# Routed experts: sorted token rows that carry their number, in place of lists of token numbers

## The edit

The token rows themselves are scattered to their expert's place in a DRAM tensor `sorted`, each 144 floats wide: 128 of the token and 16 copies of its number. The store to `xn_tok`, the lists, their load and the matmul that chose from them are gone. The place from which a tile reads is computed on VectorE from the counts. When a tile's rows are there, VectorE takes the token numbers from column 128 for the scatter of the result; rows past the end of an expert's tokens are sent to unused places. A tile's buffer is refilled only when its numbers have been taken. `sorted` is cleared once, by 64 DMAs in the first part of the program, during the scan. The diff, cut to its core (`spare` and `row_no` are tables of numbers made once on GpSimd):

```diff
+        zero_row, zeroed, cleared = sb("zero_row", [P, NT, WIDE]), S.count("k_zero_row"), S.dma("k_rows_cleared", E * TILES // NT)
...
-            weave((LM - NJ, M["sync"](eng)))
+            weave((LM - NJ, M["sync"](eng)), (LM, clear(eng)))
...
+            eng.wait_ge(cleared.sem, cleared.at(E * TILES // NT - 1))
+        def clear(eng):
+            eng.wait_ge(zeroed.sem, zeroed.at(0))
+            for k in range(E * TILES // NT):
+                eng.dma_start(sorted_rows[k * SEQ:(k + 1) * SEQ, :].rearrange("(p k) d -> p k d", k=NT), zero_row[:]).then_inc(cleared.sem, 16)
+                for _ in range(3):
+                    yield
...
+WIDE = D + 16
...
-            for s in range(NSEQ):
-                eng.wait_ge(pa.sem, pa.at(s, "xn"))
-                eng.dma_start(tokens(xn_tok, s), xn[s % 4][:]).then_inc(xn_st[s % 4].sem, 16)
-            eng.wait_ge(listed.sem, listed.at(TILES - 1))
-            eng.dma_start(rows[:], lists[:, :].rearrange("(c j l) o -> j c (l o)", l=P, j=P)).then_inc(rows_ld.sem, 16)
...
-            eng.wait_ge(spare_st.sem, spare_st.at(0))
             for s in range(NSEQ):
                 eng.wait_ge(pd.sem, pd.at(s, "slot"))
-                for t in range(s * NT, s * NT + NT):
-                    eng.indirect_dma_start(lists[:, :], bass.IndirectOffsetOnAxis(slot[:, t:t + 1], 0), K["ids"][:, t:t + 1], None).then_inc(listed.sem, 16)
-            if first:
-                eng.wait_ge(zero_st.sem, zero_st.at(0))
+                for k in range(NT):
+                    t = s * NT + k
+                    eng.indirect_dma_start(sorted_rows[:, :], bass.IndirectOffsetOnAxis(slot[:, t:t + 1], 0), xn[s % 4][:, k, :], None).then_inc(sent[s % 4].sem, 16)
             for q in range(4):
-                eng.wait_ge(xn_st[q].sem, xn_st[q].at(NSEQ // 4 - 1))
+                eng.wait_ge(sent[q].sem, sent[q].at(TILES // 4 - 1))
             eng.wait_ge(rt.sem, rt.at(0, "source"))
             for h in range(-R, RT + 2):
                 if h + R < RT:
                     if h >= 0:
                         eng.wait_ge(t_T.sem, t_T.at(h))
-                    eng.indirect_dma_start(xg[h % R][:], None, xn_tok[:, :], bass.IndirectOffsetOnAxis(source[:, h + R:h + R + 1], 0)).then_inc(xg_ld[h % R].sem, 16)
+                        eng.wait_ge(into_d.sem, into_d.at(h))
+                    eng.indirect_dma_start(xg[h % R][:], None, sorted_rows[:, :], bass.IndirectOffsetOnAxis(source[:, h + R:h + R + 1], 0)).then_inc(xg_ld[h % R].sem, 16)
                 if 0 <= h - 2 < RT:
+                    eng.wait_ge(into_d.sem, into_d.at(h - 2))
                     eng.wait_ge(t_yc.sem, t_yc.at(h - 2))
                     eng.indirect_dma_start(yr[:, :], bass.IndirectOffsetOnAxis(into[:, h - 2:h - 1], 0), yb[(h - 2) % R][:], None).then_inc(yb_st[(h - 2) % R].sem, 16)
...
             for k in range(NT):
                 t = s * NT + k
-                x = eng.activation(xn[s % 4][:, k, :], x_all[:, t, :], ACT.Identity, bias=nm[:, t:t + 1], scale=rs[:, t:t + 1])
+                x = eng.activation(xn[s % 4][:, k, 0:D], x_all[:, t, :], ACT.Identity, bias=nm[:, t:t + 1], scale=rs[:, t:t + 1])
             x.then_inc(pa.sem)
+            if s == 0:
+                eng.wait_ge(K["made"].sem, K["made"].at(0, "ids"))
+            eng.copy(xn[s % 4][:, :, D:], K["ids"][:, tokens_at(s), None].to_broadcast([P, NT, WIDE - D])).then_inc(pa.sem)
...
-        def choose(eng):
-            eng.wait_ge(rows_ld.sem, rows_ld.at(0))
-            eng.wait_ge(rt.sem, rt.at(0, "s1"))
-            YB.wait(eng)
-            for c in range(2):
-                x = eng.matmul(YB.psum[:, 0:RT], rows[:, c, :], sel[:, c, :], start=c == 0, stop=c == 1)
-            x.then_inc(chosen.sem)
-            YB.free = (rt.sem, rt.at(0, "near"))
...
-            eng.tensor_scalar(js[:], js[:], float(2 * P - 1), None, ALU.min).then_inc(rt.sem)
+            eng.tensor_scalar(js[:], js[:], float(E * TILES - 1), None, ALU.min).then_inc(rt.sem)
             eng.wait_ge(rt.sem, rt.at(0, "least"))
-            for c in range(2):
-                eng.tensor_scalar(sel[:, c, :], js[:], K["part"][:, c:c + 1], None, ALU.is_equal).then_inc(rt.sem)
-        def rows_dve(eng):
-            eng.wait_ge(chosen.sem, chosen.at(0))
-            eng.tensor_copy(into[:], YB.psum[:, 0:RT]).then_inc(rt.sem)
-            eng.tensor_scalar(near[:], YB.psum[:, 0:RT], K["last"][:, 0:1], None, ALU.min).then_inc(rt.sem)
-            eng.wait_ge(rt.sem, rt.at(0, "near"))
-            eng.tensor_copy(source[:], near[:]).then_inc(rt.sem)
+            eng.tensor_scalar(js[:], js[:], float(P), K["part"][:, 0:1], ALU.mult, ALU.add).then_inc(rt.sem)
+            eng.wait_ge(rt.sem, rt.at(0, "place"))
+            eng.tensor_copy(source[:], js[:]).then_inc(rt.sem)
+        def own_dve(eng):
+            eng.tensor_tensor(more[:], cnt[:, 1:E], cnt[:, 0:E - 1], ALU.subtract).then_inc(rt.sem)
+            eng.wait_ge(rt.sem, rt.at(0, "step"))
+            eng.scalar_tensor_tensor(more[:], ntl[:, 0:E - 1], float(P), more[:], ALU.mult, ALU.add).then_inc(rt.sem)
+            eng.wait_ge(rt.sem, rt.at(0, "more"))
+            eng.tensor_tensor(te_g[:], te_c[:], more[:, None, :].to_broadcast([P, RT, E - 1]), ALU.mult).then_inc(rt.sem)
+            eng.wait_ge(rt.sem, rt.at(0, "limits"))
+            eng.reduce_sum(own[:], te_g[:], AX.X).then_inc(rt.sem)
+            eng.wait_ge(rt.sem, rt.at(0, "limit"))
+            eng.scalar_tensor_tensor(away[:], own[:], cnt[:, 0:1], K["row_no"][:], ALU.add, ALU.is_le).then_inc(rt.sem)
+            eng.scalar_tensor_tensor(own[:], own[:], cnt[:, 0:1], K["row_no"][:], ALU.add, ALU.is_gt).then_inc(rt.sem)
+            eng.wait_ge(rt.sem, rt.at(0, "away"))
+            eng.tensor_tensor(away[:], away[:], K["spare"][:], ALU.mult).then_inc(rt.sem)
+        def number_of(eng, h):
+            if h == 0:
+                eng.wait_ge(rt.sem, rt.at(0, "spare"))
+            eng.wait_ge(xg_ld[h % R].sem, xg_ld[h % R].at(h // R))
+            eng.scalar_tensor_tensor(into[:, h:h + 1], xg[h % R][:, D:D + 1], own[:, h:h + 1], away[:, h:h + 1], ALU.mult, ALU.add).then_inc(into_d.sem)
...
+                if v == 2 * NSEQ + 3:
+                    own_dve(eng)
...
+                if h < RT:
+                    number_of(eng, h)
...
-        M = dict(xn_tok=nc.dram_tensor("xn_tok", [TOK + P, D], F32, kind="Internal").ap(),
-                 yr=nc.dram_tensor("yr", [TOK + E * TOK, D], F32, kind="Internal").ap(),
-                 lists=nc.dram_tensor("lists", [E * TOK, 1], F32, kind="Internal").ap())
+        M = dict(sorted=nc.dram_tensor("sorted", [E * TOK, WIDE], F32, kind="Internal").ap(),
+                 yr=nc.dram_tensor("yr", [TOK + RT * P, D], F32, kind="Internal").ap())
```

More of the change, by code:

```diff
@@ L824, in mamba, with front @@
     return dict(pe=pe, act=act, dve=dve, sync=sync, pool=pool, sync_weights=sync_weights, x_read=x_read, done=done)
-def front(nc, S, C, bank, lasting, xin, a, f0, K, w1):
+def front(nc, S, C, bank, lasting, xin, a, f0, K, w1, sorted_rows):
     NJ, LM, LB = E * HC, 56, 110
@@ L911, in pool @@
         def pool(eng):
+            eng.memset(zero_row[:], 0.0).then_inc(zeroed.sem)
             weave((-12, A["pool"](eng), pace), (0, split_experts(eng)), (LM - NJ, M["pool"](eng)), (LB - 12, F["pool"](eng)))
@@ L1494, in ffn1_kept @@
              steps128=sb("k_steps128", [P, TILES]), tile_no=sb("k_tile_no", [P, RT]), cap=sb("k_cap", [P, E]), ids=sb("k_ids", [P, TILES]),
-             part=sb("k_part", [P, 2]), last=sb("k_last", [P, 1]))
+             part=sb("k_part", [P, 1]), row_no=sb("k_row_no", [P, RT]), spare=sb("k_spare", [P, RT]))
     K["split"], K["dn_ld"] = S.count("k_weights_split", (E + 1) * NU, ("hi", "lo")), S.dma("k_down_loaded", E + 2)
@@ L1498, in ffn1_kept @@
     K["norms"] = [Norms(S, C, K, at_once) for at_once in (False, True)]
-    K["made"] = S.count("k_tables", 1, ("spare", "tri_f", "mask", "tri", "one_f", "one", "cap", "ids", "s128", "no", "part", "last"))
+    K["made"] = S.count("k_tables", 1, ("tri_f", "mask", "tri", "one_f", "one", "cap", "ids", "s128", "no", "part", "row_no", "spare"))
     made = K["made"]
@@ L1508, in numbers, with pool @@
         eng.iota(out, [[step, out.shape[1]]], base=base, channel_multiplier=across, allow_small_or_imprecise_dtypes=True).then_inc(made.sem)
-    def pool(eng, spare, tri_f):
-        eng.iota(spare[:], [[P * P, 2], [1, P]], base=TOK, channel_multiplier=P, allow_small_or_imprecise_dtypes=True).then_inc(made.sem)
+    def pool(eng, tri_f):
         eng.memset(tri_f[:], 1.0).then_inc(made.sem)
@@ L1524, in pool @@
         numbers(eng, K["part"][:], P, 0, 1)
-        numbers(eng, K["last"][:], 1, TOK, 1)
+        numbers(eng, K["row_no"][:], P, 0, 1)
+        numbers(eng, K["spare"][:], P, TOK, 1)
     K["pool"], K["weights"] = pool, weights
@@ L1535, in ffn1 @@
     EJ, AJ = NE * HC, NSEQ * HC
-    xn_tok, yr, lists = M["xn_tok"], M["yr"], M["lists"]
+    sorted_rows, yr = M["sorted"], M["yr"]
```

(71 more changed lines are left out.)

## The computation

```python
def _L1_ffn_ref(x, w1s, w2s, w3s, W1, W2, W3, Wg):
    xf = x.reshape(-1, C)
    shared = geglu(xf, w1s, w2s, w3s)
    logits = xf @ Wg
    idx = jnp.argmax(logits, axis=-1)
    final = jnp.zeros_like(xf)
    for e in range(N_EXPERTS):
        y = geglu(xf, W1[e], W2[e], W3[e])
        final = final + jnp.where((idx == e)[:, None], y, 0.0)
    return (shared + final).reshape(B, T, C)
...
x = x + 0.5 * _L1_ffn_ref(_layernorm(x, axis=-1), ...)
x = x + _L1_attn_ref(_layernorm(x, axis=-1), ...)
x = x + 0.5 * _L1_ffn_ref(_layernorm(x, axis=-1), ...)
```

## The kernel as it stood

| what | value |
|---|---|
| median of 3 runs | 2053.49 us (2048.67 to 2055.59) |
| the profiled execution | 2043.62 us, its span 2041.9 us |
| mean granted TensorE clock | 0.945 of full speed |
| TensorE matmul busy | 1802.0 us, 88% of the span |
| VectorE, ScalarE, GpSimd busy | 1227.1, 1201.7, 1198.8 us |
| TensorE busy, 1820 to 1864 us (last slots of routing) | 36.89 of 44 us |
| TensorE busy, 1864 to 1880 us | 7.17 of 16 us |
| TensorE busy, 1890 to 2010 us (tiles of the second run) | 111.05 of 120 us |

### One profiled run, no edit

One profiled execution on the slowest core, in us unless ns is written; L12 is line 12 of the kernel. 1 busy time (PEld: TensorE's weight loads), 2 busy tenths in 40 slices (PEclk: granted clock), 3 DMA queues, 4 the chain that ended last, 5 costly groups with the idle time before them and its releaser, 6 DMA issues. The chain is left out here.

```text
span 2041.9 us, 35741 instructions
## 1 busy us (share of the span) xinstructions
PE 1802.0 (88%) x12301; PEld 1557.4 (76%) x12301; DVE 1227.1 (60%) x2840; ACT 1201.7 (59%) x1974; POOL 1198.8 (59%) x1178
## 2 busy tenths in 40 slices
PE   7999988989899899977889968997699999876997
PEld 6877777778778778766679857775599999866876
DVE  2358877777677776788874443332577776443332
ACT  3567777677877768777655432432566666431432
POOL 3157875767668676697976133664455555332564
PEclk9999989999999899998899878998799999887999
DMA  4022221212112122222314040111554553040113
GB/s 136 1 83 75 80 68 59 71 60 81 66 59 78 54 83 63 67 85 74 104 37 140 24 23 15 42 42 56 170 139 126 151 131 109 19 26 12 39 42 100
DMA packets 121050, 147.50 MB, mean 72 GB/s; under 512 B 14189, under 2 KB 65450, under 8 KB 120874
## 3 DMA queue, kind: packets, MB, share of 16 engines
q1 hardware_dynamic: 113706, 134.69, 23.8%
q0 software_dynamic: 7168, 10.53, 1.9%
HBM read 113.88 MB, written 31.29 MB: 71 GB/s over the span
## 5 line engine op out<-in xcount | busy, mean ns | idle before, releaser
L746 POOL TENSOR_TENSOR db<-du_m,bt 128x512 f32<-128x512 f32 x256 | 328.7, 1285 | 176.0 <-DVE bank L751 175.9
L751 DVE TENSOR_TENSOR_SCAN bank<-bank,db 128x512 f32<-128x512 f32 x256 | 312.6, 1221 | 30.0 <-ACT bank L736 29.6
L777 POOL TENSOR_TENSOR y_m<-y_m,ph 128x512 f32<-128x512 f32 x240 | 307.7, 1283 | 0.4 <-DVE ph L766 0.4
L736 ACT ACTIVATE bank<-dt_m,a_neg 128x512 f32<-128x512 f32 x256 | 176.2, 688 | 85.6 <-DVE ph L766 77.4
L766 DVE TENSOR_TENSOR ph<-bank,ct 128x512 f32<-128x512 f32 x240 | 166.0, 692 | 12.4 <-POOL y_m L777 4.4
L1077 POOL TENSOR_TENSOR s_a<-s_a,mx_a 128x768 f32<-128x768 f32 x64 | 94.5, 1477 | 101.5 <-DVE mx_a L1278 101.5
L1309 PE MATMUL bank<-vb_a,pT_a 96*128 96x64 f32 x1024 | 121.5, 272 | 0.2 <-DVE o_a L1320 0.2
L1309 PEld LDWEIGHTS bank<-vb_a,pT_a 96*128 96x128 f32 x1024 | 119.4, 192 | 0.3 <-DVE o_a L1320 0.3
L351 PEld LDWEIGHTS bank<-dn,hf2b 128*128 128x128 f32 x680 | 90.0, 193 | 14.2 <-DVE x_all L411 4.9
L351 PEld LDWEIGHTS bank<-dn,hf0b 128*128 128x128 f32 x688 | 92.3, 196 | 10.9 <-DVE x_all L411 2.8
L351 PEld LDWEIGHTS bank<-dn,hf1b 128*128 128x128 f32 x680 | 92.9, 198 | 8.2
(11 more groups left out here) (440 smaller groups left out, 5015.0 us busy)
## 6 DMA issues: line engine op xcount, KB each, us to landing
bt<-bc_rows SPq DMA_DIRECT2D x128, 256.0 KB, 3.2
ct<-bc_rows SPq DMA_DIRECT2D x128, 256.0 KB, 3.1
k_strips_a<-k_rows SPq DMA_DIRECT2D x32, 256.0 KB, 3.1
q_strips_a<-q_rows SPq DMA_DIRECT2D x32, 256.0 KB, 3.9
q_rows<-q_hi_a SPq DMA_DIRECT2D x16, 256.0 KB, 3.0
q_rows<-q_lo_a SPq DMA_DIRECT2D x16, 256.0 KB, 3.3
k_rows<-k_hi_a SPq DMA_DIRECT2D x16, 256.0 KB, 3.4
k_rows<-k_lo_a SPq DMA_DIRECT2D x16, 256.0 KB, 3.7
```

Source lines behind the costliest of these rows:

```text
L736: eng.activation(DH[J % 2][:], dt[s % 2][:, j % NH, :], ACT.Exp, scale=a_neg[:, j % NH, j // NH:j // NH + 1]).then_inc(da_done.sem)
L746: eng.tensor_tensor(db[J % RD][:], du[s % 2][:, j % NH, :], bt[N % RB][:], ALU.mult).then_inc(db_done.sem)
L751: eng.tensor_tensor_scan(DH[J % 2][:], DH[J % 2][:], db[J % RD][:], 0.0, ALU.mult, ALU.add).then_inc(hs_done.sem)
L777: eng.tensor_tensor(y[s % 2][:, j % NH, :], y[s % 2][:, j % NH, :], ph[J % RP][:], ALU.add).then_inc(ys_done.sem)
```

## A guess before measuring

The prediction took TensorE to bound the expert layer except where its work waits for routing. From 2053.5 us it took 19.6 us (11.2 and 8.4) and added 1.5 us of costs: 2035 us, 8 times in 10 between 2026 and 2046.

## Measured

The edit saved 2.9% of the run time.

The kernel after took 1992.72 us (1989.69 to 1999.33, 4 runs) against 2054.54 us for the kernel before (2048.67 to 2057.89, 4 runs). The ratio is 0.9706, with a 95% interval of 0.9673 to 0.974: 62 us less, where 18 us less had been forecast (2035 us against 2053.5). The profiled execution of before took 2043.62 us, 10.9 us less than its median, that of after 1993.59 us, close to its own. So the two traces differ by only 50.1 us of span, and it is this difference that can be laid out by stage.

What follows compares the result with a forecast made beforehand.

Steps and rivals of the forecast that it cites:

- The step that failed: Expert layer: TensorE bounds it except where its work waits for routing; 19.6 us saved in the two runs together.
- a scatter of 512-byte rows: End of the layer: issued at 2014.35, read at 2016.68, so landed in at most 2.3 us; assumed for 576-byte rows too.
- The wait at the end of routing: Before the first tile: no wait left; 11.2 us saved in the second run, 8.4 us in the first, partly an estimate.
- The costs: Longer VectorE table chain, ScalarE copy per sequence, VectorE operation per tile and clearing writes: 1.5 us charged for all.
- The operation per tile: In the tiles: one VectorE operation each, in an engine that waits there; part of the 1.5 us charged for all.
- The warning that a later release of the buffer would slow the tiles: Tiles: refill two tiles later; if TensorE waits 0.35 us in each of 80, 28 us return, 2063 us; slower: chance 0.05.
- The clearing writes: During the scan: 64 writes of 295 KB on a DMA system with much idle time; part of the 1.5 us charged.

## Review

### Why the prediction was wrong

**The time.** 2035 us was forecast, with a range of 2026 to 2046, and 1992.72 us was measured. The direction was right and the size was not: 62 us instead of 18.

**The step that failed.** The prediction said that TensorE bounds the expert layer except where it waits at the end of routing, so it put the gain in routing itself, the stretch from the first normalised token to the last slot number, at nothing. It read the 12.31 us between the last list scatter and its reader and, beside it, a scatter of 512-byte rows that lands in 2.3 us, and used the difference once, behind the last scatter. But 31 scatters of the same kind had gone before it. Their price was in routing: 86.2 and 89.4 us before, 63.3 us in both runs after, 49.0 us together. In the second run 17.7 of its 26 us were idle time of TensorE and 8.3 us the lower granted clock, 0.77 on the mean instead of 0.90.

**The main cause.** Writes of 4-byte token numbers side by side in DRAM. With the kernel before left as it was, its token stores, list load and choosing matmul included, but with the same 4-byte numbers written 64 bytes apart, the kernel took 1989.66 us (ratio 0.9672 to 2060.2 us for before beside it), about what the whole change gives (1992.72 us, 0.9706), and the scatter landed in 2.1 us and not in 12.3. With 64-byte elements it took 1988.72 us. With the side-by-side numbers put into the kernel after, in place of the rows, it took 2069.59 us. These three runs show that the distance of the places is the cause, not the size of the element, the number of DMAs, the store of the tokens or the list. Spacing also spreads the writes over a region sixteen times as large, and the two were not told apart. (The first two send tiles to fixed places and have no operation per tile: their tile loops take 123 us each and not 129, 12 us less in all. With loops as long as after's they would stand near 2001 us, an estimate; the token stores and the list, which the change also removes, are then worth some 9 us of its 62. By the stages in the traces it is 13 to 16 us: routing took 70.2 and 66.7 us with 64-byte elements and 70.0 and 71.0 us with spaced ones, against 63.3 us twice, and the stretch from there to the first tile's expert 19.9 and 21.6 us, 19.7 and 20.0 us, against 19.3 us twice.)

**How it reaches TensorE.** Only in part shown. During routing the packets of the token stores, in the queue q1, took 93 ns each instead of 28, and one 16 KB packet of the instruction queue q8 took 5.2 us instead of 0.93, though the scatters' own packets show almost no time. VectorE stood 12.63 us ahead of a copy whose inputs were there, TensorE behind it, whose granted clock fell to 0.50. What held VectorE stays open. Late instructions are a guess that the trace does not bear out: from 1794 to 1813 us it has packets of the token stores and of the scatters, and none of an instruction queue. Only at the next stop is one under way, the slow one, from about 1837 to 1842 us, while VectorE and ScalarE stood until 1841.85 and 1841.15; that they waited for it is not shown. With the side-by-side scatters in the kernel after, one path is plain: ScalarE waited 8.0 us for a buffer until its scatter had landed. The Trainium skill, "DMA: Bandwidth & Descriptors", section "Back-pressure in remote DMA", says for another kind of DMA (between the SBUFs of two cores) that stalled writes stall the source engine's other queues too; the token stores' 93 ns in a queue that holds no 4-byte write agree with that here. "Runtime: NRT & Kernel Launch" of the Trainium skill, section "Instruction fetch mechanics", says that an engine refills its instruction memory in blocks of 16 KiB by DMA; the packets of q8 (102 of them, 1.67 MB) agree in size, those of the other instruction queue, q14 (8 KB), do not.

**Nearness and not size.** 4-byte writes 64 bytes apart landed in 2.1 us and side by side in 12.3 us, and 64-byte elements landed in 2.1 us too. So what matters in this range is whether the places written lie near each other. The Trainium skill, "DMA: Bandwidth & Descriptors", section "Specifications", gives 512 bytes as the smallest transfer at full rate, with read-modify-write below. By size alone, the spaced writes should have stayed as slow as those side by side; the measurement decides.

**The wait at the end of routing.** The forecast here was that TensorE's wait behind the last scatter goes, for 8.4 and 11.2 us. It went: the scatter had landed by the time of the first gather, TensorE did not wait ahead of the first tile, and 9.5 and 11.1 us were saved. But the prediction credited this to the list, its load and its matmul being gone, and they were not what held TensorE. With the numbers spaced and all three kept, the choosing matmul started without a wait, and the same stretch fell from 28.8 and 30.4 us to 19.7 and 20.0 us.

**The costs.** 1.5 us were charged for all, and the tiles alone cost 15.6 us. The operation per tile was said to hide in VectorE's idle time. It did not: the tile loops grew from 121.2 and 121.3 to 129.5 and 128.6 us, and with the operation and its waits gone they took 121.6 and 122.0 us, and the kernel 1973.31 us (2 runs, 2044.09 us for before beside them). The warning that a later release of the buffer would slow the tiles named the right loop, but the wrong reason: with the numbers taken two tiles earlier the loops took 127.7 and 131.6 us. The gain missed in routing and the cost missed in the tiles had opposite signs: had the tiles cost nothing, the time would have come out still further below 2035 us. The clearing writes, 18.9 MB in the scan, stayed harmless: the part up to the first run of the layer grew by 2.5 us, of 1149.4, and in three other kernels with the same clearing it took 1146.7, 1148.0 and 1151.6 us, so no cost of theirs is seen.

### What to carry to other kernels

When a small scatter takes far longer to land than other scatters, count how many like it there are and look at the stretch where they are issued: here the wait that was seen once, behind the last scatter, was the smaller part (20.6 of 69.6 us). DMA engines that count as full at 7 GB/s, as in the kernel before, are a sign, but a quiet DMA system is no all-clear: with the same scatters and no token stores beside them, the engines stood at a share of 0.02 and routing was as slow, 98.0 and 94.2 us. For numbers scattered to places next to each other, try padding first, to 64 bytes here, before the algorithm is rebuilt to avoid them; that one edit took 70.5 us off the median of before in the same comparison (2060.2 us). Loading a list back from places 64 bytes apart was not part of that run, which loaded the old list unchanged and sent tiles to fixed places; the price of such a load is not known. An operation per tile in an engine that is 40% busy can still cost 0.2 us a tile, so what can be computed once for all tiles should be.

### What the runs showed that was not expected

- Scatters of 4-byte elements side by side (128 per DMA, 32 DMAs per run of the layer) landed 12.3 us after their issue, and up to 19.7 us with no token stores beside them; the same elements 64 bytes apart landed in 2.1 us. Distances between 4 and 64 bytes were not tried.
- The profile books this time to others: q0, which holds the scatters, shows 1.2% of the engines' time, q1 beside it 29.0%. While the last scatter was under way (1863 to 1873 us) all 16 engines count as idle.
- The kernel before varied from 2044.17 to 2066.69 us in 13 runs of one comparison, the version after with side-by-side writes by 26 us in 8 runs. Those without such writes varied by 2 to 10 us, in only 2 to 4 runs each.
- One operation of 0.21 us per tile on VectorE lengthened the tile loop by 7 us with rows of 576 bytes and by 3 us with rows of 512 bytes; why the two go together is open.
